# Part products on GpSimd, the last four steps written out among the experts, a head in three groups

**Trace summary.** How to read it: one execution, slowest core, us unless ns; L and a number is a source line. 1 busy time by engine, 2 the same in 40 slices (tenths; PEclk the granted TensorE clock), 3 DMA queues, 4 the chain that set the end, 5 groups by cost and what they waited for, 6 DMA issues and landing times. The chain is left out here.

```text
span 167.1 us, 9691 instructions; the slowest of 8 cores (165.5 to 167.1 us)
## 1 busy us (share of the span) xinstructions
PE 137.2 (82%) x4142; PEld 125.7 (75%) x4142; DVE 138.9 (83%) x412; ACT 103.2 (62%) x304; POOL 57.4 (34%) x137
## 2 busy tenths in 40 slices
PE   0786678982668999878989993899999999799992
PEld 0555577662568899878989892799898999689881
DVE  1354997989999999979997898769999999984663
ACT  3243394998986623999343333198688778645970
POOL 2142079503401124213222221326272654527330
PEclk9999978997555555555555555569999999999999
DMA  4850000001114666643121221000000000000000
GB/s 67 237 172 0 0 4 0 2 0 37 37 39 130 193 188 206 201 147 130 67 69 67 69 94 40 0 0 4 2 0 0 22 0 4 16 0 20 0 0 16
DMA packets 8243, 9.51 MB, mean 57 GB/s; under 512 B 1434, under 2 KB 6178, under 8 KB 8226
## 3 DMA queue, kind: packets, MB, share of 16 engines
q1 hardware_dynamic: 7794, 9.24, 18.0%
q10 hardware_dynamic: 432, 0.07, 0.3%
HBM read 5.14 MB, written 0.26 MB: 32 GB/s over the span
## 5 line engine op out<-in xcount | busy, mean ns | idle before, releaser
L1421 PE MATMUL ps<-left_factors,turned 32*32 32x17 f32 x3584 | 53.7, 210 | 10.1 <-PEq L1417 8.6
L1421 PEld LDWEIGHTS ps<-left_factors,turned 32*32 32x32 f32 x3584 | 51.8, 148 | 12.2 <-issue 12.0
L1467 PE MATMUL ps<-h2t,gu_sb 128*128 128x128 f32 x256 | 35.3, 292 | 0.0
L1467 PEld LDWEIGHTS ps<-h2t,gu_sb 128*128 128x128 f32 x256 | 32.9, 205 | 0.6
L406 POOL TENSOR_TENSOR left_factors<-left_factors,u_sb 128x8 f32<-128x8 f32 x48 | 13.0, 273 | 50.8 <-ACT left_factors L600 50.8
L644 ACT ACTIVATE up<-ps,bgu 128x128 f32<-128x128 f32 x64 | 20.0, 367 | 13.4 <-PE ps L1467 8.4
L600 ACT ACTIVATE left_factors<-ps 128x136 f32<-128x136 f32 x48 | 13.4, 287 | 19.3 <-PE ps L1421 19.0
L419 POOL TENSOR_SCALAR up<-up 128x256 f32<-128x256 f32 x32 | 15.2, 475 | 19.1 <-ACT up L644 17.9
L583 ACT ACTIVATE pad<-gates,cst_sb 128x512 f32<-128x512 f32 (+1 forms) x32 | 21.1, 702 | 0.2 <-DVE gates L932 0.2
L648 ACT ACTIVATE sg<-ps,bgu 128x128 f32<-128x128 f32 x64 | 20.2, 377 | 0.0
L1480 PE MATMUL ps<-dn_sb,hid 128*128 128x128 f32 x128 | 18.6, 283 | 1.1 <-DVE yacc L1059 0.9
(11 more groups left out here) (113 smaller groups left out, 175.1 us busy)
## 6 DMA issues: line engine op xcount, KB each, us to landing
path<-left_factors SPq DMA_DIRECT2D x28, 136.0 KB, 2.0
gu_sb<-gu SPq DMA_DIRECT2D x8, 256.0 KB, 3.1
wl_sb<-wl SPq DMA_DIRECT2D x3, 384.0 KB, 7.5
dn_sb<-dn SPq DMA_DIRECT2D x4, 256.0 KB
sg<-wmod SPq DMA_DIRECT2D x1, 256.0 KB, 8.2
out<-res SPq DMA_DIRECT2D x4, 64.0 KB, 1.6
x_sb<-x SPq DMA_DIRECT2D x1, 192.0 KB, 4.9
sg<-wmod SPq DMA_DIRECT2D x1, 128.0 KB, 4.1
```

The source lines that it names most:

```text
L1421: last = nc.tensor.matmul(step_bank(half)[rows, c, :], turned[rows, slot, half * RUNS + c, :], left[rows, slot, half, c, :], start=True, s ...
L1467: last = nc.tensor.matmul(bank[:, q * P:(q + 1) * P], gu[:, e, q * P:(q + 1) * P], h2t[:, m % 2, :], start=True, stop=True)
```

**Old kernel.**

- time, median of 3: 168.93 us (168.75 to 169.06)
- the profiled execution: its time, its span: 168.95 us, 167.1 us
- busy in the span: PE, DVE, ACT, POOL: 137.2, 138.9, 103.2, 57.4 us
- 26 to 60 us: PE, DVE busy; granted clock: 25.5, 32.5 of 34 us; 0.70
- 60 to 86 us: 23.4, 24.5 of 26 us; 0.50
- 92 to 112 us: 16.6, 16.4 of 20 us; 0.51
- 112 to 124 us: 11.7, 11.0 of 12 us; 1.00
- 124 to 135 us: 10.7, 10.8 of 11 us; 1.00
- 135 to 148 us: 11.7, 12.7 of 13 us; 1.00
- 148 to 167 us: 15.8, 10.6 of 19 us; 0.98

**Reference program.**

```
h = layernorm(x) * (1 + ca) + sa                     # ca, sa, ga, cb, sb, gb from silu(c) @ wmod
# attention part: a linear recurrence over the tokens, 8 heads of 16
n = rmsnorm(h, norm_w)
v = n @ W_v.T ; gates = softmax(n @ W_a.T, 17 wide)  # a0 = gates[0], A = gates[1:], 16 x 16 for each token and head
state[t] = A[t] @ state[t-1] + a0[t] * v[t]          # y[t] = state[t]
x = x + ga * (h + y @ W_out.T)
# feed-forward part: 8 experts, the top 4 weighted by softmax of their logits
h = layernorm(x) * (1 + cb) + sb
gate, up = h @ gate_up[e].T + bias ; gate = min(gate, 7) ; up = clip(up, -7, 7)
out[e] = ((up + 1) * gate * sigmoid(1.702 * gate)) @ down[e].T + down_bias[e]
x = x + gb * sum_e combine[e] * out[e]
```

**Modification.** The choice of a part's states moves from VectorE to two ScalarE copies and a GpSimd addition; for parts 3 and 5 the products with them are GpSimd's too. TensorE's loop has 24 steps, and the last four are written out between projection, router and first experts. The first norm works in groups of 1, 1 and 2 row blocks instead of 1 and 3. The unscaled expert weights are no longer made; the down bias is scaled instead. The orders of all five engines' lists and of the PSUM banks of the ring are set anew to fit.

```diff
-        GROUPS = [(0, 1), (1, NCH)]
+        GROUPS = [(0, 1), (1, 2), (2, NCH)]
-        RANK, WEIGH = 4, 5
+        RANK, WEIGH = 4, 4
# GpSimd
+            def choose(h):
+                pool.wait_ge(picked_ok, 2 * (h + 1))
+                if h >= 2:
+                    pool.wait_ge(terms_ok, h - 1)
+                nc.gpsimd.tensor_tensor(chosen[:, h % 2, :, :], picked[:, h % 2, 0, :, :], picked[:, h % 2, 1, :, :], ALU.add
+                                        ).then_inc(chosen_ok, 1)
+            def fill_terms(h):
...
+                nc.gpsimd.tensor_tensor(terms[:, :, :, :].rearrange("p l c k -> p l (c k)"), inside,
+                                        first.unsqueeze(1).broadcast_to([P, LEVELS, RUNS * M1]), ALU.mult).then_inc(terms_ok, 1)
...
             add_inputs(24, 1)
+            second_rstd(0)
             add_inputs(25, 0)
             add_inputs(25, 1)
+            choose(3)
+            fill_terms(3)
             add_inputs(26, 0)
             add_inputs(26, 1)
-            second_rstd(0)
             router_exp(0)
             clamp_up(0, 0)
+            choose(4)
...
             clamp_up(0, 6)
+            choose(5)
+            router_exp(1)
+            fill_terms(5)
             clamp_up(0, 7)
# ScalarE
-                nc.scalar.activation(picked[:, h % 2, :, :], states[:, h * RUNS:(h + 1) * RUNS, 1, :], ACT.Copy, scale=odd
-                                     ).then_inc(picked_ok, 1)
+                first = states[:, h * RUNS:(h + 1) * RUNS, :, :]
+                nc.scalar.activation(picked[:, h % 2, 0, :, :], first[:, :, 0, :], ACT.Copy, scale=even).then_inc(picked_ok, 1)
+                nc.scalar.activation(picked[:, h % 2, 1, :, :], first[:, :, 1, :], ACT.Copy, scale=odd).then_inc(picked_ok, 1)
+                    nc.scalar.activation(dba[:, :], db[:, :], ACT.Copy, scale=ALPHA).then_inc(dba_ok, 1)
# VectorE
-            def choose(h):
...
-                nc.vector.tensor_scalar(comb[:, :], rsl[:, :], rrec[:, 0:1], None, ALU.mult).then_inc(weigh, 1)
...
             first_stats(1)
+            first_stats(2)
             first_rms_norm(0)
             first_h(1)
+            first_h(2)
             first_rms_norm(1)
             early_max()
+            first_rms_norm(2)
             late_max()
# TensorE
-                nc.tensor.transpose(misc(0)[0:E, :], comb[:, :], ident).then_inc(combt_ps, 1)
+                nc.tensor.transpose(misc(0)[0:E, :], comb_a[:, m % 2, :], ident).then_inc(combt_ps, 1)
...
-                with nc.tensor.Fori(0, STEPS // SLOTS):
+                with nc.tensor.Fori(0, LOOPED // SLOTS):                 # LOOPED = 24
...
-            all_steps()
+            column_modulation()
+            looped_steps()
+            late_step(24, 0)
             project_y(0)
+            late_step(24, 1)
+            late_step(25, 0)
+            late_step(25, 1)
             turn_second_h(0)
+            late_step(26, 0)
+            late_step(26, 1)
             route(0)
             gate_up(0, 0)
             gate_up(0, 1)
+            late_step(27, 0)
+            late_step(27, 1)
             gate_up(0, 2)
```

More of the change, by code:

```diff
@@ L53 @@
 SLOTS = 4
+LOOPED = 24
 STEPS = NCH * LEVELS
@@ L397, in finish @@
                 nc.gpsimd.tensor_tensor(res[:, m, :], gy[:, :], xn[:, m, :], ALU.add).then_inc(res_ok, 1)
+            def choose(h):
[5 more added lines that the diff above has]
+            def fill_terms(h):
+                g, half = h // HALVES, h % HALVES
+                pool.wait_ge(chosen_ok, h + 1)
+                for k in range(max(0, LEVELS * (g + 1) - SLOTS), LEVELS * (g + 1)):
+                    pool.wait_ge(path_ok[k % SLOTS], 16 * (k // SLOTS + 1))
+                if h:
+                    pool.wait_ge(y_ok, h)
+                inside = path[:, g, :, half * RUNS:(half + 1) * RUNS, :].rearrange("p l c k -> p l (c k)")
+                first = chosen[:, h % 2, :, :].rearrange("p c k -> p (c k)")
+                nc.gpsimd.tensor_tensor(terms[:, :, :, :].rearrange("p l c k -> p l (c k)"), inside,
+                                        first.unsqueeze(1).broadcast_to([P, LEVELS, RUNS * M1]), ALU.mult).then_inc(terms_ok, 1)
             def add_inputs(k, half):
@@ L444, in _ @@
             add_inputs(5, 1)
+            inputs_u(4)
+            inputs_u(5)
             add_inputs(7, 0)
@@ L674, in _ @@
             hn_out(0)
+            squares(1)
+            squares(2)
+            act.wait_ge(in_cst, 16)
+            hn_out(1)
             act.wait_ge(pool_const, 2)
             nc.scalar.activation(warm_exp[:, :], euler[:, 0:1], ACT.Exp)
-            squares(1)
-            act.wait_ge(in_cst, 16)
-            hn_out(1)
+            logits_out("group", 0)
             gate_exp(0)
-            modulation_out()
-            logits_out("group", 0)
-            logits_out("group", 1)
             first_v_out()
@@ L687, in _ @@
             gate_up_bias()
+            hn_out(2)
+            logits_out("group", 1)
             logits_out("group", 2)
-            columns_out()
             logits_out("group", 3)
-            begin(0, 0)
+            modulation_out()
             logits_out("group", 4)
             logits_out("pair", 0)
+            logits_out("pair", 1)
             pads(0, 0, 0)
-            logits_out("pair", 1)
             pads(0, 0, 1)
             logits_out("pair", 2)
+            logits_out("pair", 3)
+            begin(0, 0)
+            logits_out("pair", 4)
             begin(0, 1)
-            pads(0, 1, 0)
-            logits_out("pair", 3)
+            logits_out("pair", 5)
             gate_exp(2)
-            logits_out("pair", 4)
-            logits_out("pair", 5)
             gate_exp(3)
@@ L738, in _ @@
             begin(1, 0)
+            pads(2, 0, 0)
             step_out(6, 1)
+            pads(2, 0, 1)
             begin(1, 1)
             step_out(7, 0)
+            pads(2, 1, 0)
+            pads(2, 1, 1)
             step_out(7, 1)
+            pads(2, 2, 0)
             step_out(8, 0)
+            gate_exp(6)
             step_out(8, 1)
+            pads(2, 2, 1)
             step_out(9, 0)
+            pads(2, 3, 0)
+            pads(2, 3, 1)
             step_out(9, 1)
@@ L1119, in _ @@
             sub_max(4)
+            turn(3)
             sub_max(5)
-            turn(2)
-            turn(3)
-            row_max(6)
-            row_max(7)
-            sub_max(6)
-            sub_max(7)
-            turn(4)
-            row_sum(4)
-            turn(5)
-            row_sum(5)
-            scan_sum(0)
-            row_sum(6)
-            scan_turn(0)
-            row_sum(7)
-            turn(6)
-            scan_sum(1)
-            row_inverse(4)
-            scan_turn(1)
-            normalise(4)
-            turn(7)
-            scan_sum(2)
-            row_inverse(5)
-            scan_turn(2)
-            normalise(5)
-            scan_sum(3)
-            row_inverse(6)
-            scan_turn(3)
-            normalise(6)
-            turn(8)
-            scan_sum(4)
-            row_inverse(7)
-            scan_turn(4)
+            row_sum(4)
+            turn(4)
+            row_sum(5)
+            row_inverse(4)
+            row_inverse(5)
+            normalise(4)
+            normalise(5)
+            turn(5)
+            scan_sum(0)
+            row_max(6)
+            scan_turn(0)
+            sub_max(6)
+            scan_sum(1)
+            turn(6)
+            scan_turn(1)
+            row_max(7)
+            row_sum(6)
+            scan_sum(2)
+            row_inverse(6)
+            turn(7)
+            scan_turn(2)
+            normalise(6)
+            scan_sum(3)
+            turn(8)
+            scan_turn(3)
+            sub_max(7)
+            scan_runs(4, 6)
+            scan_sum(6)
+            row_sum(7)
+            scan_turn(6)
+            row_inverse(7)
+            scan_sum(7)
+            turn(9)
+            scan_turn(7)
+            fill_terms(0)
+            scan_sum(8)
             normalise(7)
-            turn(9)
-            scan_runs(5, 8)
-            scan_sum(8)
-            choose(0)
             scan_turn(8)
-            fill_terms(0)
+            turn(10)
             scan_sum(9)
-            turn(10)
+            turn(11)
             scan_turn(9)
             fill_states(0)
-            turn(11)
-            scan_runs(10, 15)
-            scan_sum(15)
+            scan_runs(10, 14)
+            scan_sum(14)
             turn(12)
-            scan_turn(15)
-            choose(1)
+            scan_turn(14)
+            scan_runs(15, 16)
+            turn(13)
             scan_sum(16)
@@ L1180, in _ @@
             scan_turn(19)
-            scan_runs(20, 23)
-            scan_sum(23)
-            choose(2)
-            scan_turn(23)
-            fill_terms(2)
+            scan_runs(20, 24)
             turn(15)
             scan_sum(24)
-            fill_states(2)
-            scan_turn(24)
-            scan_runs(25, 32)
-            scan_sum(32)
-            second_stats(0)
```

(183 more changed lines are left out.)

250 lines of the change are left out of this document (110 added, 140 removed).

**After the run.** Faster: a run takes 1.5% less time than it did.

| | before | after |
|---|---|---|
| time, median of all 8 runs | 168.84 us | 167.14 us (164.92 to 168.99) |
| ratio | | 0.9847 (0.9814 to 0.988), 166.3 us |
| spans of the 8 cores in the profiled execution, median | 166.3 us | 163.4 us (161.4 to 164.7) |
| spans of the cores in all executions, median | 166.3 us | 162.3 us |
| VectorE, TensorE, GpSimd busy | 138.9, 137.2, 57.4 us | 137.5, 136.3, 63.6 us |

The spread grew from 0.5 to 4 us. The median core gained more than the slowest, which sets the time: 4.0 us of span.

The account below looks back on a forecast made before the run. VectorE and TensorE were taken to bound the stretch in which the experts run (34.4 and 34.1 of 36 us busy). 1.2 + 3.0 + 1.5 - 1.2 gave 4.5 us gained, so 164.4 us, range 161.0 to 168.0 us.

Parts of the forecast that it names:

- GpSimd's products: Among the experts: a product of 952 takes about 2.4 us on GpSimd; with shared waits, a charge of 1.2 us.
- Head in three groups: In the head: one row block alone shortens the pass before its factor, so the first maximum starts sooner; 1.2 us gained.
- Last four steps among the first experts: In the middle: steps fill TensorE's 2.52 us wait before the transposed second norm and half a microsecond of router; 3.0 us.
- Less VectorE work: Among the experts: VectorE loses 4.9 us of choices, products and weights, of which 1.5 us reach the end.
- The clock: Steps among the experts keep TensorE's clock low 12 us longer, costing 5 us: 170 us; chance of slower by over 0.2%: 0.12.

**Why the time came out within the range, and the sum did not hold.**

The forecast was 164.4 us, between 161 and 168, and faster. It was faster, by 1.5% (2.6 us; 1.7 us by the median of all runs, 167.14 us), inside the range but at its upper half, and in part by luck: a gain of 2.2 us that the sum did not have stood in for terms that came out smaller or did not come.

The main cause of the gain is the new order of the engines' lists in the softmax and the first 19 steps: put alone into the kernel before, with all steps in the loop, choice and products on VectorE and two groups, it took 166.43 us, ratio 0.9868, which is 2.2 us, against 2.6 us for the whole change. The third group in the head and the written-out steps brought 1.75 and 1.4 us in the median core; GpSimd's products, falls of the clock and a wider spread between the cores took most of them back. VectorE was full before (busy for 30.8 of 32 us from 28 to 60 us). With the new order, on core 4, the first factors are turned at 30.7 us in place of 32.9 us and TensorE's logits are done sooner, so that the first step starts at 32.2 us in place of 36.2 us. At the fifth step the lead is 4.5 us, and at the end of the steps 2.6 us (2.3 us in the median core); all behind them follows. The fifth step's factors are turned at 38.6 us, before the maxima of parts 4 and 5, and no longer at 46.1 us behind them, but TensorE's wait just ahead of that step only went from 1.64 to 1.25 us. Which engine's list does how much of it was not separated. The forecast gave the reordering no term: that is the step that failed.

Term by term (a span is a core's time from its first to its last instruction; spans are medians over the cores of all executions unless said otherwise):

- Head in three groups, 1.2 us forecast: borne out in size. With two groups again the kernel took 167.96 us, ratio 0.9952 against 0.9847, and its span is 164.05 us against 162.3 us. The way to it is not shown: in the traces, one execution of each kernel, the first factors are turned no later with two groups.
- Last four steps among the first experts, 3.0 us forecast: the mechanism held, the size at the end did not. The 2.52 us wait for the second norm is gone, and with the steps back in the loop (products on VectorE in both) TensorE's projection of the second 128 tokens starts 2.5 us later. At the end it is 1.4 us by the span, 0.9 us by the time with overlapping intervals.
- Less VectorE work, 1.5 us forecast: nothing of it was seen among the experts. From the second tokens' projection to the end, the kernel before takes 52.6 us, and the best variant, with the choice and the weights off VectorE and no fall of the clock, 53.0 us. TensorE sets this stretch (34.1 of 36 us busy before). With all steps in the loop and the products on VectorE, the changed kernel starts its first projection at 95.5 us, and the kernel before with the new order alone at 97.6 us; the third group, the first three choices off VectorE and the order of the later steps were not told apart in these 2.1 us.
- GpSimd's products, 1.2 us of cost forecast. The 2.4 us estimate for one was near (2.20 us), but the cost was laid to GpSimd's own queue. It lies on VectorE: an instruction of VectorE that starts beside such a product ends with it, 0.25 us becoming 1.82 and 2.13 us. The Trainium skill, "SBUF — State Buffer", section "Who interferes with whom", says that a VectorE instruction with two SBUF inputs contends with a GpSimd one that reads SBUF, and that the loser waits out the whole instruction; the scan products and the 8-column product agree. So moving a product of 1.17 us to GpSimd took away 1.17 us of VectorE's work and gave it 1.6 to 1.9 us of waiting. Alone, on the kernel before, the move made it 3.1 us slower (171.86 us, ratio 1.0197), since there it held up the second norm and the expert weights that TensorE waited for. In the changed kernel it costs 0.7 us of span, which is not clear of the scatter between executions; with TensorE's idle time filled in both it costs 1.85 us of span, of which the traces show 0.95 us behind the second tokens' projection (53.97 against 53.02 us).
- The clock, named as the way to a slower kernel by 5 us with steps among the experts keeping it low: it came otherwise. The steps do not keep it down; it is 0.80 in the median core from 100 to 106 us, at 0.50 on all cores before. But it falls again between 118 and 136 us on seven of eight cores, on core 4 after TensorE was idle for 3.6 of 12 us in waits of at most about 1 us. Filling them with 11 useless matmuls kept it at 1.00 on every core from 118 to 148 us and saved 1.35 us from the second tokens' projection to the end, and 1.6 us with the products on VectorE (0.75 and 1.9 us of span over all executions). Each core falls at its own moment or not at all, and the slowest sets the time. So the runs spread over 4 us, and the time gained only 2.6 us where the median core gained 4.0. With the idle time filled and the products on VectorE five runs lay within 1.3 us (162.97 to 164.31), and with the idle time left and the products on VectorE four lay within 3.0 us (165.11 to 168.14).

The ledger in these spans, in part an estimate, as the parts were measured in different kernels: 166.3 us before; the order takes 2.25, the third group 1.75, the written-out steps 1.4, which gives 160.9; GpSimd's products add 0.7 and the falls 0.75 (1.35 by the traces), 162.35 to 162.95; the changed kernel has 162.3, which leaves at most 0.65 us for the choices and weights off VectorE. By the scatter between executions none of these steps is known to better than about 0.5 us. With the products on VectorE and the idle time filled the kernel took 163.85 us, ratio 0.9677: twice the gain of the change.

**What to carry to other kernels.**

Where one engine is full and others wait for its results, the order of the lists can be worth more than what is taken off it (here 2.2 us, against at most 0.65 us for the choices and weights): look first at what stands ahead of the instruction that the other engine waits for, and give a wholesale reordering its own term. Before moving an elementwise product to GpSimd, look at what VectorE would run beside it: if that reads SBUF twice, the move can cost VectorE more than it takes off, as it did here. Where TensorE gets ahead and then waits in short pieces, look at the granted clock of every core behind that stretch, and judge by the slowest core. And where cores of one kernel differ by some us, don't judge a part by one profiled execution of each kernel: here the third group looked worthless in two of them, and was worth 1.75 us over eighteen.

**What the runs showed of the hardware.**

- A GpSimd product of 128 x 952 took 2.2 us, and a VectorE instruction that started behind it, by 0.07 to 0.84 us, ended with it, whether it had 8, 34 or 128 columns (2.07, 1.82 to 2.14 and 2.20 us, in place of 0.30, 0.25 and 0.37 us; the latest one, of 8 columns, took 1.43 us). Scan products that by the profile began 0.02 us ahead of it were held up as well (2.27 and 2.29 us, on cores 5 and 2), one that began 0.07 us ahead was not (0.26 us). One of those held up, the second norm, reads a single tensor and two columns of scalars, so that it is not only instructions with two tensors. Others ran beside the product unharmed: on core 0 a transpose of 128 x 32 took 0.20 us and a multiply and add with one of its inputs in PSUM 0.35 us.
- TensorE's clock fell from 2.4 to 1.2 GHz on 7 of 8 cores; on core 4 it did so after a stretch in which TensorE was still busy for 8.4 of 12 us (118 to 130 us) and no wait was much over 1 us. Core 2, with the same list and nearly the same waits, had no fall. The Trainium skill, "TensorE: Matmul & The Clock Gate", section "Part 1: The HAM clock gate (the 'warmup' mystery)", says that the gate has only these two levels; the traces agree (0.50 and 1.00 in the windows, and values between them where a window holds a change).
- From the third to the fourth projection TensorE took 18.18 us at 2.4 GHz on all sixteen cores of the two kernels with filled idle time, and mostly 19.77 us with a fall in it.
